# Two mirrored gathers summed in flight by the DMA, and row statistics, a scale and a power moved between engines

## The chip, the cores and the metric

One core of one Trainium2 chip runs the kernel. The metric is the device time of one launch in microseconds. The time before is the median of three runs.

## What is computed

The input gives 64 channels of 128 rows with 1024 positions each. Every channel goes through three stages: a diagonal state-space kernel that generates the rows `h`, an autocorrelation attention on the normalised rows, and a linear layer with mixed LoRA experts on the rows normalised again.

```python
h = _L0_tok_ref(L0_tok_log_dt, L0_tok_Lambda, x, 1024)
h = h + _L0_attn_ref(_layernorm(h, axis=-1))
h = h + _L0_ffn_ref(_layernorm(h, axis=-1), ...)
...
# attention, for one row x of length L = 1024
f = jnp.fft.rfft(xh, axis=-1)
corr = jnp.fft.irfft(f * jnp.conj(f), n=L, axis=-1)
weights, delay = jax.lax.top_k(corr, int(math.log(L)))     # 6 lags
tmp_corr = jax.nn.softmax(weights, axis=-1)
pattern = take_along_axis(xh, (arange(L) + delay) % L)
delays_agg = jnp.sum(pattern * tmp_corr[..., None], axis=-2)
...
# feed-forward
coeffs = softmax(mean(x) @ Wq.T @ lora_keys.T / sqrt(K))
out = x @ W_org.T + sum_e coeffs[e] * (x @ lora_down[e]) @ lora_up[e]
```

The autocorrelation of a real row is symmetric, so lag `l` and lag `L - l` have the same value. The six highest are therefore lag 0, three lags from 1 to 512, and the mirrors of the first two of them (a lag of 512 is its own mirror, and the third lag's mirror then takes its place).

## The kernel before

Three blocks follow one another. `tables` and `generate` make the rows `h` and store them in HBM (`k_rows`), up to about 300 us. `tower` then works through 64 tiles of 128 rows by 1024 positions. It is a software pipeline: step i handles tile i+3 in its first normalisation and folding, tile i+2 in the transform, the power and the choice of lags, tile i+1 in the summing of the gathers and the second normalisation, and tile i in the feed-forward products. The tile is meant where a number stands in brackets below. A loop of 29 rounds with two steps each makes up most of it. Each engine has its own program, written out by hand, and runs it strictly in that order; semaphores tie the engines together. `upto(engine, name, r, u, off)` waits until tile i+off has passed the point `name`.

In one step of the kernel before, the engines do this, in this order:

- **TensorE**: forward transform (2) into `fe`, line 1123; mean of the scores; down product (0), line 1099; two chunks of the base product; backward transform (2), line 1131, which waits for the transposed power `pT`; the other six base chunks, line 1106; eight transposes of the normalised tile (1), line 1137; LoRA up product (0), line 1114.
- **VectorE**: statistics of `kt` (3) with bn_stats; output of the tile before, line 975; gathers 0 and 1 times their weights onto `part_sum` (1), line 959; maximum of the scores; gather 2; reciprocal; low half of the power, `ph[:,1]`, line 993, which the DMA then transposes; gather 3; `hs`, the down product times the coefficients (0), line 1000; even folding (3), lines 1006 to 1013; low half of `hs`; gather 4 and with it `x2` (1), line 963, and its statistics; the correlation `cb` (2), its eight maxima, their indices, the six lags and values, which end in `vals_ready`, line 1048; low half of the folds `fh`; softmax weights `wf`; low half of the transposed tile and the score products.
- **ScalarE**: normalised `xn` (3), line 857; square of `fe`, line 862; exponent of the scores; high halves of power, `hs` and folds; copy of the odd part; normalised `x2n` (1); exponent of the correlation values; high half of the transposed tile, line 917; `part_sum` from `kb` (2), line 926, which ends in `acc0_done`.
- **GpSimd**: power of -0.5 and shift of the first normalisation (3); sum of the two squares, `pw` (2), line 816; odd folding (3), lines 820 to 827; power and shift of the second (1), lines 830 and 832; the addresses `idx` (2), line 840, after `vals_ready`; a drain; five indirect DMAs, line 843, each 128 rows of 4 KB from a doubled copy of the rows in HBM (`k_twice`).
- **SyncE** issues all other DMAs in a fixed order: `kt` (4), output, transposition `pT`, two copies to `k_twice` (3), transpositions `hT` and `foT`, and `kb` (3), line 781, which waits for `acc0_done` (2).

## Time and profile before

| | |
|---|---|
| median of 3 runs | 2235.45 us (2233.57 to 2239.88) |
| profiled execution: time, span | 2227.65 us, 2225.9 us |
| mean granted TensorE clock | 0.942 |
| TensorE matmul busy | 1863.2 us |
| VectorE busy | 1747.2 us |
| ScalarE busy | 880.3 us |
| GpSimd busy | 896.4 us |
| mean share of the 16 DMA engines while the loop runs (400 to 2100 us) | 0.7 |

Times in the views are microseconds from the start of the span, unless marked ns. An engine named with a q at its end (DVEq) is its queue: drains and semaphores. DVE is VectorE, ACT ScalarE, POOL GpSimd, PE TensorE, SP SyncE. The words "idle before, releaser" tell how long an engine stood idle ahead of an instruction and what ended that. The wait of an engine which is not on the path that sets the end costs nothing.

### The profile page before, as it was taken

How to read it: one execution, taken by the hardware profiler on the slowest of the kernel's cores; microseconds unless marked ns; L12 is line 12 of the kernel's file. 1: busy time of each engine (PE TensorE's matmuls, PEld its weight loads, DVE VectorE, ACT ScalarE, POOL GpSimd, SP SyncE). 2: the span in 40 equal slices, each digit the busy share in tenths (PEclk: the TensorE clock that was granted, in tenths of full speed). 3: DMA queues.
4: the chain of work that ended last, by engine and by line, in shares of the span. 5: the costliest groups of instructions: out<-in, count | busy, mean ns of one | idle time of the engine just before them, and what ended most of it. 6: DMA issues, size and time to landing. Idle time of an engine off the chain costs nothing.

```text
span 2225.9 us, 32317 instructions
## 1 busy us (share of the span) xinstructions
PE 1863.2 (84%) x9620; PEld 1031.6 (46%) x9620; DVE 1747.2 (78%) x3520; ACT 880.3 (40%) x2395; POOL 896.4 (40%) x913
## 2 busy tenths in 40 slices
PE   0477526999999999999998999999998999989999
PEld 0355413444444444444444454444444444444444
DVE  8999657788777778878877778878787777877873
ACT  6799733333333333333333333333333333333331
POOL 3000044444444444444444444444444444444431
PEclk9988857999999999999999999999999999999999
DMA  5377775677777766677777776667676776666662
GB/s 211 99 220 218 213 262 156 211 217 226 220 209 226 220 204 206 206 214 217 226 218 211 224 217 201 207 211 217 217 226 206 223 223 209 206 204 209 216 189 86
DMA packets 388360, 461.93 MB, mean 208 GB/s; under 512 B 280560, under 2 KB 280944, under 8 KB 388208
## 3 DMA queue, kind: packets, MB, share of 16 engines
q1 hardware_dynamic: 342256, 293.86, 44.8%
q0 software_dynamic: 46080, 167.79, 23.1%
q8 instruction: 10, 0.16, 0.0%
q14 instruction: 14, 0.11, 0.0%
HBM read 260.25 MB, written 134.22 MB: 177 GB/s over the span
## 4 chain that ended last, share of the span: by engine, by line
DMA 24%; DVE 19%; DVEq 18%; issue 11%; PE 6%; POOL 4%; POOLq 3%; ACT 1%; ACTq 0%; SPq 0%
DMA gb<-k_twice,idx 23%; DVE part_sum L959 5%; DVEq L960 4%; DVEq L1021 4%; PE acc L1106 4%; POOL gb L843 4%; POOLq L841 3%; DVEq L1008 3%; DVE ph L993 3%; DVE st L942 2%; DVEq L944 2%; DVE m L1029 2%; DVEq L1033 2%; DMA pT<-ph 1%; DVE fo L1012 1%
## 5 line engine op out<-in xcount | busy, mean ns | idle before, releaser
L1106 PE MATMUL acc<-w,xT 128*128 128x512 f16 x3072 | 709.6, 389 | 0.0
L1106 PEld LDWEIGHTS acc<-w,xT 128*128 128x128 f16 x3072 | 309.4, 101 | 371.7 <-issue 34.2
L959 DVE SCALAR_TENSOR_TENSOR part_sum<-gb,wfac,part_sum 128x1024 f32<-128x1024 f32 x256 | 377.3, 1474 | 131.0 <-DMA gb<-k_twice,idx 127.0
L843 POOL DMA_INDIRECT gb<-k_twice,idx x320 | 314.9, 984 | 154.2 <-issue 154.2
L1114 PE MATMUL acc<-u,hT 128*128 128x512 f16 x1536 | 342.0, 379 | 0.0
L1099 PE MATMUL hps<-d,xT 128*128 128x512 f16 x1536 | 341.9, 379 | 0.0
L1131 PE MATMUL fe<-inv,pT 128*128 128x258 f16 x768 | 129.0, 334 | 177.9 <-DMA pT<-ph 177.9
L1123 PE MATMUL fe<-fwd,foT 128*128 128x256 f16 x1536 | 185.4, 279 | 52.9 <-DMA foT<-fh 52.9
L1099 PEld LDWEIGHTS hps<-d,xT 128*128 128x128 f16 x1536 | 150.9, 101 | 166.5 <-issue 0.3
L1114 PEld LDWEIGHTS acc<-u,hT 128*128 128x128 f16 x1536 | 150.3, 98 | 167.1
L830 POOL TENSOR_TENSOR n<-c,mhalf 128x1 f32<-128x1 f32 x64 | 35.2, 550 | 468.9 <-DVEq L949 468.9
L857 ACT ACTIVATE xn<-kt,n 128x1024 f32<-128x1024 f32 x64 | 79.4, 1241 | 300.4 <-POOL n L810 300.4
L582 PE MATMUL ps_k<-wav,wp 128*128 128x256 f32 x512 | 136.6, 433 | 71.6 <-DVE wp L566 71.6
L1123 PEld LDWEIGHTS fe<-fwd,foT 128*128 128x128 f16 x1536 | 153.1, 100 | 89.1 <-issue 50.1
L1131 PEld LDWEIGHTS fe<-inv,pT 128*128 128x128 f16 x768 | 84.3, 115 | 228.9 <-issue 207.3
L917 ACT ACTIVATE xT<-tr 128x128 f16<-128x128 f32 x512 | 133.6, 292 | 114.5 <-PE acc L1106 99.3
L1080 DVE TENSOR_TENSOR xT<-tr,xT 128x512 f16<-128x512 f32 x128 | 88.5, 692 | 109.1 <-ACT xT L917 109.0
L877 ACT ACTIVATE hh<-hs 128x512 f16<-128x512 f32 x64 | 40.3, 630 | 327.7 <-DVE hs L1000 327.7
L840 POOL TENSOR_TENSOR idx<-lag,rowbase 128x5 uint32<-128x5 uint32 x64 | 75.6, 1180 | 221.2 <-DVEq L1048 221.2
L816 POOL TENSOR_TENSOR pw<-sq 128x512 f32<-128x512 f32 x64 | 96.4, 1507 | 155.4 <-ACT sq L862 155.4
L904 ACT ACTIVATE x2n<-x,n 128x1024 f32<-128x1024 f32 x64 | 79.4, 1240 | 200.7 <-POOL n L832 200.7
L582 PEld LDWEIGHTS ps_k<-wav,wp 128*128 128x128 f32 x512 | 111.4, 220 | 96.6 <-ACT kst L522 42.4
(180 smaller groups left out, 2643.2 us busy)
## 6 DMA issues: line engine op xcount, KB each, us to landing
k_twice<-kt SPq DMA_DIRECT2D x128, 512.0 KB, 3.6
k_rows<-kst SPq DMA_DIRECT2D x64, 512.0 KB, 6.4
kt<-k_rows SPq DMA_DIRECT2D x64, 512.0 KB, 10.3
kb<-k_rows SPq DMA_DIRECT2D x64, 512.0 KB, 8.3
out<-x SPq DMA_DIRECT2D x64, 512.0 KB, 9.4
gb<-k_twice,idx POOLq DMA_INDIRECT x320, 8.8
wa<-in_w_re SPq DMA_DIRECT2D x16, 256.0 KB, 2.8
wb<-in_w_im SPq DMA_DIRECT2D x16, 256.0 KB, 3.0
```

The source lines that it names most:

```text
L582: last = nc.tensor.matmul(ps[:, j, q * PART:(q + 1) * PART], wp[:, u, j, 2 * q:2 * q + 2].rearrange("p a c -> p (a c)"), wav[:, u, j], sta ...
L816: G.tensor_tensor(pw[:, :], sq[:, 0], sq[:, 1], ALU.add).then_inc(S["p_ready"], 1)
L843: G.indirect_dma_start(gb[:, s], None, twice[u % 2], bass.IndirectOffsetOnAxis(ap=idx[:, s:s + 1], axis=0)).then_inc(gathered[s], 16)
L917: last = A(xT[:, t, 0, c], tr[:, b, (c % 4) * P:(c % 4 + 1) * P], ACT.Copy, accum_out=xsum[:, c:c + 1])
L959: stt(part_sum[:, :], gb[:, s], wf[:, t, s:s + 1], part_sum[:, :], ALU.mult, ALU.add)
L960: dve.drain()
L1021: dve.drain()
L1099: m = mm(hps[:, :], x[:, a, c], d16[:, b, c], start=first, stop=last)
L1106: m = mm(acc[:, o], x[:, a, c], w16[:, b, c, o * 512:(o + 1) * 512], start=c == 0 and (a, b) == (0, 0), stop=False, skip_group_check=True)
L1114: m = mm(acc[:, o], hT[:, a, c], u16[:, b, c, o * 512:(o + 1) * 512], start=False, stop=c == RC - 1 and a == 1, skip_group_check=True)
L1123: m = mm(fe[:, part // 2, (part % 2) * Q:(part % 2 + 1) * Q], foT[:, a, 2 * part + c], fwd[:, b, 2 * part + c], start=c == 0 and (a, b) == ...
L1131: m = mm(fe[:, part, 0:MS], pT[:, a, 2 * part + c], inv[:, b, 2 * part + c], start=c == 0 and (a, b) == (0, 0), stop=c == 1 and a == 1)
```

## The change

- The five plain gathers become three (lags 0 to 2 of the list, into `gb[0]` to `gb[2]`). When gather 0 has landed, GpSimd issues a gather of its mirrored lag onto the same buffer, with an addition done by the DMA; the same for gather 1. The mirrored lag has the weight of its partner, so that VectorE sums three buffers instead of five: `gb[2]`, `gb[0]`, `gb[1]`, each at another place of its program than before.
- The drain between `idx` and the gathers becomes a semaphore wait. `max_index` is no longer followed by a drain, and the case of lag 512 is handled with predicated copies in place of products with masks.
- The statistics of the first normalisation leave VectorE. ScalarE sweeps the tile twice, a step earlier than before (tile i+4 in step i, between the copy of the odd part and `x2n`): a copy with a row sum, then, after GpSimd has made the negative mean, a square with a row sum. GpSimd makes mean, variance, power and shift from them with five small operations, ahead of `idx` in its order.
- `xn` moves on ScalarE from the head of the step to behind the high half of the power. `hs` is made by ScalarE as eight products of 128x64, each with its expert's coefficient, which VectorE makes with one more small operation.
- The power `pw` goes from GpSimd to VectorE. `part_sum` from `kb` goes ahead of the eight activations `xT` on ScalarE. SyncE's program is the same.

```diff
+GATHERS = 3
+LAGS = 5
...
+def scale1(r, u, off):
+    a = (u + off) % 2
+    upto(pool, "row_sum", r, u, off)
+    G.tensor_tensor(c1[:, a, 1:2], rows1[:, 0:1], per[:, 0:1], ALU.mult).then_inc(S["mean1"], 1)
+    upto(pool, "row_squares", r, u, off)
+    G.tensor_tensor(share[:, :], rows1[:, 1:2], per[:, 1:2], ALU.mult).then_inc(S["share1"], 1)
+    upto(pool, "share1", r, u, off)
+    G.tensor_tensor(c1[:, a, 0:1], share[:, :], per[:, 2:3], ALU.add).then_inc(S["stats1"], 1)
+    upto(pool, "stats1", r, u, off)
+    upto(pool, "kept1", r, u, off - 2)
+    G.tensor_tensor(n1[:, a, 0:1], c1[:, a, 0:1], mhalf[:, :], ALU.pow).then_inc(S["rstd1"], 1)
+    upto(pool, "rstd1", r, u, off)
+    G.tensor_tensor(n1[:, a, 1:2], c1[:, a, 1:2], n1[:, a, 0:1], ALU.mult).then_inc(S["norm1"], 1)
...
+def landed(s, r, u):
+    if isinstance(r, int):
+        pool.wait_ge(gathered[s], 16 * (2 * r + u + 3))
+    else:
+        pool.wait_ge(gathered[s], r * 32 + 16 * (u + 3))
...
-    if has(r, u, 2):
-        upto(pool, "p_hi", r, u, 1)
-        upto(pool, "p_lo", r, u, 1)
-        upto(pool, "sq_done", r, u, 2)
-        G.tensor_tensor(pw[:, :], sq[:, 0], sq[:, 1], ALU.add).then_inc(S["p_ready"], 1)
+    if at(r, u, FIRST):
+        scale1(r, u, 3)
...
+    if has(r, u, 4):
+        scale1(r, u, 4)
...
-        G.tensor_tensor(idx[:, :], lag[:, :], rowbase[:, :].broadcast_to([P, GATHERS]), ALU.add)
-        pool.drain()
+        G.tensor_tensor(idx[:, :], lag[:, :], rowbase[:, :].broadcast_to([P, LAGS]), ALU.add)\
+            .then_inc(S["idx_ready"], 1)
+        upto(pool, "idx_ready", r, u, 2)
+        pool.sem_inc(may_gather, 1)
         for s in range(GATHERS):
             G.indirect_dma_start(gb[:, s], None, twice[u % 2],
                                  bass.IndirectOffsetOnAxis(ap=idx[:, s:s + 1], axis=0)).then_inc(gathered[s], 16)
+        for s in range(2):
+            landed(s, r, u)
+            pool.sem_inc(may_gather, 1)
+            G.indirect_dma_start(gb[:, s], None, twice[u % 2],
+                                 bass.IndirectOffsetOnAxis(ap=idx[:, 3 + s:4 + s], axis=0),
+                                 compute_op=ALU.add).then_inc(mirrored[s], 16)
...
+def rows(r, u, off):
+    a = (u + off) % 2
+    dma_upto(act, k_loaded, r, u, off)
+    A(swept[:, :], kt[:, a], ACT.Copy, accum_out=rows1[:, 0:1]).then_inc(S["row_sum"], 1)
+    upto(act, "mean1", r, u, off)
+    A(swept[:, :], kt[:, a], ACT.Square, bias=c1[:, a, 1:2], accum_out=rows1[:, 1:2])\
+        .then_inc(S["row_squares"], 1)
...
-    if has(r, u, 3):
...
-        A(xn[:, :], kt[:, a], ACT.Identity, scale=n1[:, a, 0:1], bias=n1[:, a, 1:2]).then_inc(S["xn_ready"], 1)
+    if at(r, u, FIRST):
+        rows(r, u, 3)
...
+    if has(r, u, 3):
...
+        A(xn[:, :], kt[:, a], ACT.Identity, scale=n1[:, a, 0:1], bias=n1[:, a, 1:2]).then_inc(S["xn_ready"], 1)
...
+        upto(act, "coef_ready", r, u, 0)
+        upto(act, "down_done", r, u, 0)
+        for e in range(E):
+            last = A(hs[:, e * R:(e + 1) * R], hps[:, e * R:(e + 1) * R], ACT.Copy, scale=coef[:, e:e + 1])
+        last.then_inc(S["hs_ready"], 1)
...
+    if has(r, u, 4):
+        rows(r, u, 4)
...
+    if has(r, u, 2):
+        t = u % 2
+        upto(act, "x2_ready", r, u, 1)
+        upto(act, "wf_ready", r, u, 2)
+        dma_upto(act, base_loaded, r, u, 2)
+        A(part_sum[:, :], kb[:, :], ACT.Identity, scale=wf[:, t, 3:4], bias=wf[:, t, 4:5])\
+            .then_inc(S["acc0_done"], 1)
...
                 last = A(xT[:, t, 0, c], tr[:, b, (c % 4) * P:(c % 4 + 1) * P], ACT.Copy,
                          accum_out=xsum[:, c:c + 1])
             last.then_inc(S["xT_hi"], 1)
-    if has(r, u, 2):
...
-        A(part_sum[:, :], kb[:, :], ACT.Identity, scale=wf[:, t, 6:7], bias=wf[:, t, 7:8])\
-            .then_inc(S["acc0_done"], 1)
...
-def gather_sum(r, u, slots):
+def gather_sum(r, u, s):
...
+    arrived = gathered[s] if s == 2 else mirrored[s]
+    if isinstance(r, int):
+        dve.wait_ge(arrived, 16 * (2 * r + u + 2))
+    else:
+        dve.wait_ge(arrived, r * 32 + 16 * (u + 2))
+    if s != 1:
...
-    if has(r, u, 3):
-        a = (u + 3) % 2
-        dma_upto(dve, k_loaded, r, u, 3)
-        stats(kt[:, a], st, mv, c1[:, a], "stats1")
...
+    if has(r, u, 0):
+        upto(dve, "mean_done", r, u, 0)
+        V.tensor_reduce(soft[:, 0:1], mean[:, :], axis=AX, op=ALU.max)
+        dve.drain()
+        ts(soft[:, 1:2], soft[:, 0:1], -SCORE).then_inc(S["smax_done"], 1)
+    if has(r, u, 2):
+        upto(dve, "sq_done", r, u, 2)
+        V.tensor_tensor(pw[:, :], sq[:, 0], sq[:, 1], ALU.add).then_inc(S["p_ready"], 1)
+        V.tensor_copy(nk[:, :], n1[:, u % 2]).then_inc(S["kept1"], 1)
     if has(r, u, 1):
         upto(dve, "acc0_done", r, u, 1)
-        gather_sum(r, u, (0, 1))
...
-        gather_sum(r, u, (2,))
+        gather_sum(r, u, 2)
...
         V.reciprocal(soft[:, 3:4], soft[:, 2:3])
+        dve.drain()
+        ts(coef[:, :], ex8[:, :], soft[:, 3:4]).then_inc(S["coef_ready"], 1)
     if has(r, u, 2):
         upto(dve, "p_hi", r, u, 2)
         V.tensor_tensor(ph[:, 1], pw[:, :], ph[:, 0], ALU.subtract).then_inc(S["p_lo"], 1)
-    if has(r, u, 1):
-        gather_sum(r, u, (3,))
-    if has(r, u, 0):
-        dve.drain()
-        upto(dve, "h_hi", r, u, -1)
-        upto(dve, "down_done", r, u, 0)
-        stt(hs[:, :].rearrange("p (e r) -> p e r", e=E), hps[:, :].rearrange("p (e r) -> p e r", e=E),
-            soft[:, 3:4], ex8[:, :].unsqueeze(2).broadcast_to([P, E, R]), ALU.mult, ALU.mult)\
-            .then_inc(S["hs_ready"], 1)
...
+        V.tensor_tensor(fo[:, 1], lo, hi, ALU.subtract).then_inc(S["even_folded"], 1)
+    if has(r, u, 1):
+        gather_sum(r, u, 0)
     if has(r, u, 0):
-        dve.drain()
...
-        gather_sum(r, u, (4,))
+        gather_sum(r, u, 1)
...
-        V.max(m8[:, :], cb[:, 1:HALF + 1])
-        dve.drain()
-        V.max_index(i8[:, :], m8[:, :], cb[:, 1:HALF + 1])
-        dve.drain()
-        ts(lag[:, 0:3], i8[:, 0:3], 1.0, None, ALU.add)
-        ts(mir[:, :], i8[:, 0:3], -1.0, float(L - 1), ALU.mult, ALU.add)
+        V.max(best[:, 1], cb[:, 1:HALF + 1])
+        dve.drain()
+        V.max_index(i8[:, :], best[:, 1], cb[:, 1:HALF + 1])
+        V.tensor_copy(pick[:, 1, 0:3], best[:, 1, 0:3])
+        V.tensor_copy(pick[:, 1, 3:4], cb[:, 0:1])
+        ts(nv0[:, :], cb[:, 0:1], -1.0)
+        dve.drain()
         ts(own[:, :], i8[:, 0:2], float(HALF - 1), None, ALU.is_equal)
-        dve.drain()
-        ts(notown[:, :], own[:, :], -1.0, 1.0, ALU.mult, ALU.add)
-        dve.drain()
-        V.tensor_tensor(keep[:, 0:2], notown[:, :], mir[:, 0:2], ALU.mult)
-        V.tensor_tensor(keep[:, 2:4], notown[:, :], m8[:, 0:2], ALU.mult)
-        V.tensor_copy(val[:, 0:3], m8[:, 0:3])
-        V.tensor_copy(val[:, 5:6], cb[:, 0:1])
-        ts(nv0[:, :], cb[:, 0:1], -1.0)
-        dve.drain()
-        stt(lag[:, 3:5], own[:, :], mir[:, 2:3], keep[:, 0:2], ALU.mult, ALU.add)
-        stt(val[:, 3:5], own[:, :], m8[:, 2:3], keep[:, 2:4], ALU.mult, ALU.add)
+        V.tensor_copy(best[:, 0, 0:3], i8[:, 0:3])
+        V.tensor_copy(pick[:, 0, 0:3], i8[:, 0:3])
+        dve.drain()
+        V.copy_predicated(pick[:, :, 0:2], own[:, :].unsqueeze(1).broadcast_to([P, 2, 2]),
+                          best[:, :, 2:3].broadcast_to([P, 2, 2]))
+        V.copy_predicated(pick[:, :, 2], own[:, 0:1].broadcast_to([P, 2]), best[:, :, 0])
+        dve.drain()
+        V.copy_predicated(pick[:, :, 2], own[:, 1:2].broadcast_to([P, 2]), best[:, :, 1])
+        ts(lag[:, 3:5], pick[:, 0, 0:2], -1.0, float(L - 1), ALU.mult, ALU.add)
+        dve.drain()
+        ts(lag[:, 0:3], pick[:, 0, 0:3], 1.0, None, ALU.add)
         dve.drain().then_inc(S["vals_ready"], 1)
...
+        stt(wsum[:, 1:2], e4[:, 0:1], wsum[:, 0:1], e4[:, 1:2], ALU.add, ALU.add)
+        dve.drain()
+        V.reciprocal(rsum[:, 0:1], wsum[:, 1:2])
+        dve.drain()
+        V.tensor_tensor(rsum[:, 1:2], rsum[:, 0:1], nk[:, 0:1], ALU.mult)
+        dve.drain()
+        ts(wf[:, t, 0:3], e4[:, 0:3], rsum[:, 1:2])
+        ts(wf[:, t, 3:4], e4[:, 3:4], rsum[:, 1:2], 1.0, ALU.mult, ALU.add)
+        V.tensor_copy(wf[:, t, 4:5], nk[:, 1:2])
```

## Rows read from the trace of the kernel before

**Rows 1.** The page: busy time by engine; the chain by line.

```profile
PE 1863.2 (84%) x9620; PEld 1031.6 (46%) x9620; DVE 1747.2 (78%) x3520; ACT 880.3 (40%) x2395; POOL 896.4 (40%) x913
...
DMA gb<-k_twice,idx 23%; DVE part_sum L959 5%; DVEq L960 4%; DVEq L1021 4%; PE acc L1106 4%; POOL gb L843 4%; POOLq L841 3%; DVEq L1008 3%; DVE ph L993 3%; DVE st L942 2%; DVEq L944 2%; DVE m L1029 2%; DVEq L1033 2%; DMA pT<-ph 1%; DVE fo L1012 1%
```

**Rows 2.** Waits, 400 to 2100 us: total, times, longest.

```profile
PE fe L1131 <- DMA pT<-ph: 145.0, 58, 4.7
...
DVE part_sum L959 <- DMA gb<-k_twice,idx: 114.1, 108, 3.0
```

**Rows 3.** Line 963, same stretch: durations, first and last start.

```profile
L963 DVE SCALAR_TENSOR_TENSOR x<-gb,wfac,part_sum x58: 1276/1278/1280, 402.8 to 2075.0; 128x1024 f32<-128x1024 f32 x58
```

**Rows 4.** Timeline, 1000 to 1064 us: start, duration, engine, line.

```profile
999.06 1.04 POOL L843 DMA_INDIRECT gb<-k_twice,idx  x1 [1.20 <-issue]
...
1001.30 0.35 SPq L781 DMA_DIRECT2D kb<-k_rows  x1
...
1010.31 1.26 POOL L820 TENSOR_TENSOR odd<-xn 128x511 f32<-128x511 f32 x1
...
1010.91 1.75 DVE L959 SCALAR_TENSOR_TENSOR part_sum<-gb,wfac,part_sum 128x1024 f32<-128x1024 f32 x1 [2.34 <-DMA gb<-k_twice,idx]
...
1012.84 0.96 DVE L993 TENSOR_TENSOR ph<-pw,ph 128x512 f16<-128x512 f32 x1
...
1013.71 1.74 DVE L959 SCALAR_TENSOR_TENSOR part_sum<-gb,wfac,part_sum 128x1024 f32<-128x1024 f32 x1
...
1015.65 0.75 DVE L1000 SCALAR_TENSOR_TENSOR hs<-hps,soft,ex 128x512 f32<-128x512 f32 x1 [0.20 <-issue]
1016.32 0.68 DVE L1006 TENSOR_TENSOR evn<-xn 128x511 f32<-128x511 f32 x1
...
1018.74 1.28 DVE L963 SCALAR_TENSOR_TENSOR x<-gb,wfac,part_sum 128x1024 f32<-128x1024 f32 x1
...
1026.27 1.20 POOL L840 TENSOR_TENSOR idx<-lag,rowbase 128x5 uint32<-128x5 uint32 x1 [3.37 <-DVEq L1048]
...
1028.66 1.04 POOL L843 DMA_INDIRECT gb<-k_twice,idx  x1 [1.20 <-issue]
...
1032.52 0.35 SPq L781 DMA_DIRECT2D kb<-k_rows  x1
```

**Rows 5.** Chain that ended last: start and length of three third gathers' flights.

```profile
1001.66 9.22 DMA gb<-k_twice,idx
...
1031.25 8.44 DMA gb<-k_twice,idx
...
1060.25 9.13 DMA gb<-k_twice,idx
```

**Rows 6.** Line 843, 400 to 2100 us: flight times of all gathers.

```profile
DMA to landing us min/median/max: 5.9/8.8/12.2
```

**Rows 7.** Line 843, the gather issued at 999.06 us: its flight.

```profile
DMA to landing us min/median/max: 6.3/6.3/6.3
```

**Rows 8.** DMA queues, 400 to 2100 us: packets, MB, share of 16 engines.

```profile
q0 software_dynamic: 41724, 151.95, 27.5%
```

**Rows 9.** Windows: length, busy by engine, clock, DMA share, GB/s.

```profile
800.00:1200.00 400.00, 363.90 (x1936) 193.74 (x1934) 319.81 (x705) 137.75 (x373) 183.26 (x190) 0.97 0.71 217
999.00:1014.00 15.00, 14.59 (x81) 7.69 (x79) 10.68 (x18) 5.30 (x16) 11.13 (x11) 1.00 0.98 307
1014.00:1017.00 3.00, 0.00 (x0) 0.00 (x0) 2.80 (x4) 0.50 (x1) 0.37 (x1) 1.00 0.56 124
```

**Rows 10.** Groups by shape, 400 to 2100 us: busy us, mean ns.

```profile
L884 ACT ACTIVATE fh<-fo 128x1024 f16<-128x1024 f32 x58 | 61.3, 1057 | 55.4 <-DVEq L1014 55.4
...
L830 POOL TENSOR_TENSOR n<-c,mhalf 128x1 f32<-128x1 f32 x58 | 31.9, 549 | 414.2 <-DVEq L949 414.2
...
L832 POOL TENSOR_TENSOR n<-c,n 128x1 f32<-128x1 f32 x58 | 11.0, 189 | 4.5
```

**Rows 11.** Groups, first 400 us: one of the same kind.

```profile
L531 ACT ACTIVATE pr<-wb,s2b 128x64 f32<-128x64 f32 x512 | 123.8, 336 | 14.7 <-DVE s2b L548 14.7
```

93 lines of the change are left out of this document (36 added, 57 removed).

## The prediction

> **What bounds the kernel now.** I read the page first: VectorE is busy 78%, TensorE 84%, and in the chain that ended last no engine leads but the flight of the gathers, with VectorE's lines behind it [rows 1]. So a loop of dependences is to be looked for, not a full engine. The waits say the same: TensorE waits only for the transposed power (145.0 us over 58 tiles, 2.5 us each), VectorE only for gathers (114.1 us) [rows 2]. Line 963 runs once a tile: (2075.0 - 402.8)/57 = 29.34 us is the period [rows 3]. Of these TensorE works 363.9/400 x 29.34 = 26.7 us [rows 9]; that is the floor, 2.6 us lower.
>
> The timeline then gives the loop. I count from mark I, the start of `idx` (1026.27 in the tile shown, about 996.66 in the one before, which is 1.20 + 1.20 us ahead of the first gather) [rows 4]. `idx` 1.20, a gap of 1.20 and two more gathers at 1.3 us: the third gather is issued at I+5.0. Its flight is 9.22, 8.44 and 9.13 us in the three tiles shown [rows 5], a mean of 8.9. VectorE waits for exactly this one (2.34 us ahead of 1010.91) and from there is never idle for long: gather 2, `ph`, gather 3, `hs`, folds, gather 4 at 1018.74, statistics, correlation, lags, until I again: 1026.27 - 1010.91 = 15.36 us [rows 4]. Sum: 5.0 + 8.9 + 15.4 = 29.3, against 29.34; I carry 0.05 along. TensorE, its wait for `pT` included, follows this loop.
>
> **The change, step by step, on this loop.**
>
> 1. *Drain to semaphore.* The gap of 1.20 us between `idx` and the first gather [rows 4] is the only place where something could go. Between gathers the gap is 0.30, but there the set-up lies beside the gather ahead of it, which takes 1.0. Behind a wait it has no such cover, so I take 1.20 again: gain 0, at most 0.9. A mirrored gather, which stands behind a wait too, gets 1.20 as well.
> 2. *Third gather.* It stays third, at I+5.0. But `kb` is issued earlier, as `part_sum` no longer waits behind `xT`: weights are ready about 2.3 us after I (one small operation and drain more than before included), `part_sum` takes 1.3, `kb` goes at I+3.8, 1.4 us after the first gather. Before it was 1001.30 - 999.06 = 2.24 and 3.86 us after it, with flights of 9.22 and 8.44 [rows 4, 5]: 0.5 us of flight per us. The straight line gives 9.6, the nearer row 9.2; I take 9.5. Bounds: 8.4 and 9.8. The DMA engines are at 0.98 over that time [rows 9], so two gathers fewer behind it give little to one ahead of them.
> 3. *VectorE from the third gather to I.* Gone: gather 3 (1013.71 to 1015.65, 1.94) and `hs` (to 1016.32, 0.67). Added: gather 0 behind the folds, at the uncontended 1.28 plus drain, 1.4; the coefficients, a small operation with its drain, 0.25; the list of lags keeps four drained stages, +0.1. Less 0.1 for drains gone. 15.4 - 2.6 + 1.7 = 14.5 us. Bounds 14.0 (gather 2 and `ph` take 1.75 and 0.96 beside GpSimd's folding at 1010.31, 1.28 and 0.69 without) and 14.9 (all small operations 0.1 dearer). The statistics of `kt` (2.1 us) and two gather sums at the head of the step go too, but there VectorE then waits for the third gather: worth nothing. `pw` comes there, 0.7 to 1.0 us, in the same idle time.
> 4. *ScalarE.* Two sweeps at 1.06 to 1.24 us [rows 10] plus accumulator reads, and eight 128x64 products at 123.8/512 = 0.24 us [rows 11], 1.9 us: about 4.5 us a tile on an engine that is busy 10 of 29. `hs` is started with the coefficients, 2.3 us after the third gather, done at 4.3, its high half at 5.0; VectorE wants it at 6.2. Behind the sweeps stand `x2n` and the exponent; `x2n` comes some 1.5 us later, and TensorE is then still at the base chunks. `xn` comes at I+14.4 instead of I+10; GpSimd's folding starts there, where it started before (1010.31 is I+13.65).
> 5. *Row statistics ahead of `idx`.* GpSimd makes the mean only after the second normalisation's two operations, then ScalarE's square (1.3), then four small ones: 3 x 0.19 + 0.55 for the power [rows 10] + waits = 1.35. From VectorE's `stats2` this is 3.8 us; VectorE takes 4.1 from there to the lags. So `idx` is covered by 0.3 us. Without that cover it is on the loop.
> 6. *Mirrored gathers.* The first gather lands 6.3 us after its issue [rows 7], at I+8.7; mirror 0 is issued at I+9.9, mirror 1 at I+11.6. VectorE wants mirror 0 at 14.5 + 5.0 = I+19.5 (behind `ph` and the folds) and mirror 1 1.8 us later (one sum, 1.4, and the low half of `hs`), I+21.3. Mirror 1 thus may fly 9.7 us. All gathers: 5.9 to 12.2 us, median 8.8 [rows 6]. The DMA engines say more: they are full from 999 to 1014, and at 0.56 of the next 3 us [rows 9], so all eight transfers of 512 KB are through at about I+19. The change moves the same bytes and leaves no idle time ahead of that, so both mirrors are in by I+19 to 20 if an added transfer costs as much as a plain one. GpSimd is held up to I+12.6, and `odd` is queued behind that; it isn't wanted before I+14.4.
>
> Sum: 5.0 + 9.5 + 14.5 + 0.05 = 29.05 us a tile, 0.3 less. Some 62 of the 64 tiles run at this pace: 18 us off the profiled execution's 2227.65, so 2209; the median lies 7.8 above the profiled one: **2217 us**.
>
> The Trainium skill, page "DMA: Bandwidth & Descriptors", section "Anatomy of one DMA", puts a DMA issued from GpSimd at 2.0 us plus its bytes at 436 GB/s; for 512 KB that is an estimate of 3.2 us. No gather here flies under 5.9 [rows 6]. By the page's figure the mirrors would land some 6 us sooner than the loop needs; by the rows they are close to it.
>
> **Rivals.**
>
> *B, the loop opens further.* The drain's gap does go (0.9) and the flight of the third gather falls to 9.1, since two gathers less are queued. 29.05 - 1.3 = 27.75, 1.6 under today, 99 us: 2136. It needs TensorE to follow at 26.7, and its wait for `pT` to shrink. For it speaks that VectorE reaches its wait earlier; against it, the full DMA engines.
>
> *C, the added transfer is the new wait (slower).* An addition in flight must read the buffer too. One gather takes 27.5% of 1700 us by 290 gathers [rows 8] = 1.61 us of all 16 engines. If each mirror takes twice that, 3.2 us come onto full engines, and the last mirror lands at I+22.2. From the last gather sum to I: 1026.27 - 1018.74 = 7.5 [rows 4]. 22.2 + 7.5 + 0.05 = 29.75, 0.4 above today: +25 us, **2260**. It decides once mirror 1 lands after I+21.3. At the longest flight of before, 12.2 [rows 6], it lands at I+23.8: 31.35, +2.0 us a tile, 2359. For it: the serial order (land, then issue) has taken the place of five gathers side by side. Against it: what is shared is then lighter at the end. The transpositions of `pT` would share those engines as well.
> The Trainium skill, page "Collectives: The Full Stack", section "The bandwidth ceiling", says that an addition in the DMA costs no cycles of its own but needs two source reads, which halves the rate; that is this rival's doubling. By that rule the kernel comes out at 2260 and not at 2217; no row here has an adding transfer.
>
> *D, the statistics miss their cover.* If GpSimd's four products and sums take as long as its power, 0.55 instead of 0.19 [rows 10], the chain is 1.4 longer and `idx` starts 1.1 us late: 30.15, 0.8 over today: 2285, with `idx` waiting for the row sums. The cover of 0.3 is thin; but 0.19 is the mean of 58 records.
>
> *E, nothing happens.* The flight grows by as much as VectorE's chain shrinks (9.7 and 14.6, each within its bounds): 29.35, 2235.
>
> **How the numbers follow.** Forecast 0.40, its own range 2195 to 2235, which is half way to the bounds of steps 2 and 3 on either side; B 0.17 at 2136; C 0.28 at 2260 and beyond; D 0.07; E 0.08. What a measurement of this kernel tells from no change is 0.3%, 6.7 us. Faster: most of the forecast (0.29) and B (0.17), 0.46. The same: 0.09 of the forecast, E, and 0.02 of C: 0.17. Slower: C, D and 0.02 more: 0.37. The range goes from B's 2136 to short of C's upper end: 2130 to 2330.
>
> **What would show it.** Right: VectorE's wait stands at gather 2 alone, none at the mirrors; 14.5 us from there to `idx`; the third flight at 9.5; mirror 1 flies under 9.7. C: VectorE waits at the sums of gathers 0 or 1 for a DMA that only the mirrors make, and mirror 1 flies over 9.7. D: GpSimd's `idx` is released by its own chain, not by VectorE. B: the gap ahead of the first gather is 0.3. The forecast is wrong outright if TensorE's wait for `pT` grows by more than its 2.5 us, as a transposition queued behind adding transfers would make it.

## The result, and the profile after

| | before | after |
|---|---|---|
| median | 2234.5 us | 2281.9 us (4 runs, 2274.7 to 2288.4) |
| ratio | | 1.021, interval 1.017 to 1.026 |
| span of the profiled execution | 2225.9 us | 2286.6 us |
| mean granted TensorE clock | 0.942 | 0.931 |

The kernel became 2.1% slower, 47 us. The forecast was 2217 us and faster: wrong in direction. The time is inside the range.

The page of the changed kernel, against [rows 1]: busy time by engine, and the chain that ended last, by line.

```profile
PE 1888.1 (83%) x9620; PEld 1041.2 (46%) x9620; DVE 1542.7 (67%) x3264; ACT 1133.6 (50%) x3163; POOL 852.3 (37%) x1044
```

```profile
PE acc L1143 17%; DMA pT<-ph 11%; PE acc L1151 10%; DMA gb<-k_twice,idx 9%; PE fe L1160 5%; PE fe L1168 5%; DVE part_sum L1002 4%; DVEq L1042 2%; POOL gb L862 2%; ACT sq L890 2%; PE tr L1174 2%; DVE ph L1037 1%; DVEq L1003 1%; POOL idx L857
```

VectorE lost 205 us of work (1747.2 to 1542.7) and ScalarE took up 253, so the moves took place. Yet the chain changed hands: before it was the gathers' flight (23%), with `pT` at 1%; now TensorE's products lead, `pT` has 11% and the gathers 9%. The waits, against [rows 2] (400 to 2100 us: total, times, longest), are those of GpSimd's mirrors and of TensorE,

```profile
POOL gb L867 <- DMA gb<-k_twice,idx: 328.9, 107, 5.8
...
PE fe L1168 <- DMA pT<-ph: 175.2, 56, 5.0
```

and, in VectorE's own list:

```profile
DVE x L1014 <- PE acc L1151: 93.7, 56, 1.8
...
DVE cb L1060 <- ACT osb L929: 25.5, 32, 1.1
DVE part_sum L1002 <- DMA gb<-k_twice,idx: 21.6, 17, 1.9
...
DVE x L1006 <- DMA gb<-k_twice,idx: 4.0, 11, 0.6
```

TensorE's wait for `pT` rose from 2.5 to 3.1 us each. VectorE hardly waits for a gather any more (21.6 us over the stretch instead of 114.1), and for the last mirror only 4.0 us in all. Line 1006, the last sum, runs once a tile and answers to [rows 3]:

```profile
L1006 DVE SCALAR_TENSOR_TENSOR x<-gb,wfac,part_sum x56: 1275/1280/1286, 404.5 to 2071.1; 128x1024 f32<-128x1024 f32 x56
```

(2071.1 - 404.5)/55 = 30.30 us is the period, 0.96 more than 29.34; times 62 tiles that is 60 us, the difference of the two spans (60.7; the medians lie 47 us apart, as the profiled execution of the change was its longest and that of before a short one). The timeline of one tile, which answers to [rows 4] (start, duration, engine, line):

```profile
1019.49 1.20 POOL L857 TENSOR_TENSOR idx<-lag,rowbase 128x5 uint32<-128x5 uint32 x1 [0.36 <-DVEq L1083]
...
1030.02 1.57 POOL L867 DMA_INDIRECT gb<-k_twice,idx  x1 [4.92 <-DMA gb<-k_twice,idx]
...
1031.95 1.02 ACT L890 ACTIVATE sq<-fe 128x1024 f32<-128x1024 f32 x1 [5.57 <-PE fe L1160]
...
1032.57 1.55 POOL L867 DMA_INDIRECT gb<-k_twice,idx  x1 [0.97 <-DMA gb<-k_twice,idx]
...
1033.01 0.69 DVE L1025 TENSOR_TENSOR pw<-sq 128x512 f32<-128x512 f32 x1 [0.54 <-ACT sq L890]
...
1033.69 1.28 DVE L1002 SCALAR_TENSOR_TENSOR part_sum<-gb,wfac,part_sum 128x1024 f32<-128x1024 f32 x1
...
1034.33 1.23 ACT L907 ACTIVATE xn<-kt,n 128x1024 f32<-128x1024 f32 x1
...
1035.64 1.71 POOL L835 TENSOR_TENSOR odd<-xn 128x511 f32<-128x511 f32 x1 [1.52 <-ACT xn L907]
1036.14 1.76 DVE L1040 TENSOR_TENSOR evn<-xn 128x511 f32<-128x511 f32 x1
1036.32 2.31 SPq L758 DMA_TRANSPOSE pT<-ph  x1
...
1037.82 0.69 DVE L1041 COPY evn<-xn 128x2 f32<-128x2 f32 x1
...
1041.68 1.28 DVE L1006 SCALAR_TENSOR_TENSOR x<-gb,wfac,part_sum 128x1024 f32<-128x1024 f32 x1
...
1042.78 1.49 PE L1168 MATMUL fe<-inv,pT 128*128 128x258 f16 x12 [2.95 <-DMA pT<-ph]
...
1044.36 0.39 ACT L929 ACTIVATE osb<-fe 128x257 f32<-128x257 f32 x1 [3.42 <-PE fe L1168]
...
1045.04 0.43 DVE L1060 TENSOR_TENSOR cb<-fe,osb 128x257 f32<-128x257 f32 x1
...
1048.57 0.19 POOL L821 TENSOR_TENSOR n<-c,n 128x1 f32<-128x1 f32 x1
...
1049.10 1.20 POOL L857 TENSOR_TENSOR idx<-lag,rowbase 128x5 uint32<-128x5 uint32 x1 [0.34 <-DVEq L1083]
...
1051.12 1.08 POOL L862 DMA_INDIRECT gb<-k_twice,idx  x1 [0.83 <-POOL idx L857]
...
1052.95 0.37 SPq L784 DMA_DIRECT2D kb<-k_rows  x1
```

With I = 1019.49, the two mirrors are issued at I+10.5 and I+13.1 and the power's transposition at I+16.8. Their flights in that tile are, in this order (line 867 twice, then line 758; shortest, median, longest of the one record):

```profile
DMA to landing us min/median/max: 8.8/8.8/8.8
```

```profile
DMA to landing us min/median/max: 9.0/9.0/9.0
```

```profile
DMA to landing us min/median/max: 6.3/6.3/6.3
```

So the mirrors land at I+19.3 and I+22.1, and `pT` at 1042.6, I+23.1, 1.1 us behind the second mirror. Two circles carry this delay.

**The first runs through TensorE**, and the chain that ended last follows it in most tiles. Here it is for one turn, from one `pT` to the next (start, length, what; L1168 is the backward transform, L1143 the base chunks, L1151 the up product, L1160 the forward transform):

```profile
977.54 5.13 DMA pT<-ph
...
982.80 2.68 PE fe L1168 x12
985.48 8.24 PE acc L1143 x36
...
994.60 5.18 PE acc L1151 x24
999.78 2.63 PE fe L1160 x24
...
1002.50 1.03 ACT sq L890
...
1004.32 1.19 DVE part_sum L1002
...
1005.96 0.69 DVE ph L1037
...
1006.74 5.42 DMA pT<-ph
```

A late `pT` makes the backward transform late, and with it the base chunks, the up product and the next forward transform. ScalarE squares that one at I+12.5 in the tile above (1031.95), where it was I+10.9 before; `pw` comes at I+13.5, and `pT` goes no sooner. TensorE stands idle nowhere in the stretch but ahead of the backward transform: 3.1 us a tile, and 359.42/400 x 30.30 = 27.2 us of work, against 2.5 and 26.7 before. So of the 0.96 us more, some 0.6 are the wait and 0.4 to 0.5 are the same products at a lower granted clock (0.95 after and 0.97 before, in the window row below and in [rows 9]). From 900 to 1300 us the trace shows it fall from 2.4 to 1.2 GHz ten times, each time within 1.6 us of the start of a backward transform, behind a wait of 2.0 to 4.6 us for `pT`.

**The second is the old one, through VectorE.** In the tile above VectorE works without a wait from the sum of gather 2 (1033.69) to the lags, 15.4 us to `idx`. Its `cb` starts at 1045.04, 0.3 us after `osb` was there (1044.36 + 0.39); in 32 of the 56 tiles `cb` does wait for `osb` (25.5 us in all). So the period is not set in one place.

All flights of `pT` over the stretch, after,

```profile
DMA to landing us min/median/max: 3.1/5.8/7.0
```

and before (line 755):

```profile
DMA to landing us min/median/max: 3.0/3.1/3.8
```

The gathers' queue, against [rows 8] (packets, MB, share of 16 engines), and the window, against [rows 9]:

```profile
q0 software_dynamic: 40423, 147.17, 34.9%
```

```profile
800.00:1200.00 400.00, 359.42 (x1885) 190.51 (x1886) 267.45 (x648) 186.68 (x528) 170.93 (x216) 0.95 0.80 208
```

Fewer bytes in fewer tiles took a larger share: 34.9% x 1700 us / 280 gathers = 2.12 us of all 16 engines each, against 1.61. If the three plain ones cost 1.61 still, an adding one costs (5 x 2.12 - 3 x 1.61)/2 = 2.9 us, **1.8 times** a plain one, as an estimate. The packets say the same directly: in the trace most packets of 4096 bytes of a plain gather hold their DMA engine for 159 ns, and most of an adding one for 328. The DMA share went from 0.71 to 0.80.

### The profile page after: what moved, and what is told of

Read it like the earlier page. It is cut to its first block, busy times and chain, and to the rows that moved or that the text cites. A ratio compares the mean times of both kernels' runs of the same rounds, so it can differ in the third digit from the quotient of the medians.

```text
span 2286.6 us, 32704 instructions
## 1 busy us (share of the span) xinstructions
PE 1888.1 (83%) x9620; PEld 1041.2 (46%) x9620; DVE 1542.7 (67%) x3264; ACT 1133.6 (50%) x3163; POOL 852.3 (37%) x1044
## 3 DMA queue, kind: packets, MB, share of 16 engines
q0 software_dynamic: 46080, 167.79, 29.6%
## 4 chain that ended last, share of the span: by engine, by line
PE 38%; DMA 21%; DVE 11%; DVEq 6%; issue 4%; POOL 3%; ACT 3%; POOLq 0%; SPq 0%; ACTq 0%
PE acc L1143 17%; DMA pT<-ph 11%; PE acc L1151 10%; DMA gb<-k_twice,idx 9%; PE fe L1160 5%; PE fe L1168 5%; DVE part_sum L1002 4%; DVEq L1042 2%; POOL gb L862 2%; ACT sq L890 2%; PE tr L1174 2%; DVE ph L1037 1%; DVEq L1003 1%; POOL idx L857 1%; DVEq L1055 1%
## 5 line engine op out<-in xcount | busy, mean ns | idle before, releaser
L1143 PE MATMUL acc<-w,xT 128*128 128x512 f16 x3072 | 725.4, 395 | 0.0
L1143 PEld LDWEIGHTS acc<-w,xT 128*128 128x128 f16 x3072 | 314.1, 102 | 384.3 <-issue 54.6
L867 POOL DMA_INDIRECT gb<-k_twice,idx x128 | 203.3, 1588 | 380.4 <-DMA gb<-k_twice,idx 365.9
L1151 PE MATMUL acc<-u,hT 128*128 128x512 f16 x1536 | 342.0, 379 | 0.0
L1168 PE MATMUL fe<-inv,pT 128*128 128x258 f16 x768 | 140.1, 354 | 217.9 <-DMA pT<-ph 217.9
L890 ACT ACTIVATE sq<-fe 128x1024 f32<-128x1024 f32 x64 | 65.5, 1024 | 345.0 <-PE fe L1160 345.0
L862 POOL DMA_INDIRECT gb<-k_twice,idx x192 | 197.3, 1027 | 92.3 <-POOL idx L857 52.1
L1151 PEld LDWEIGHTS acc<-u,hT 128*128 128x128 f16 x1536 | 150.3, 98 | 167.0
L1160 PE MATMUL fe<-fwd,foT 128*128 128x256 f16 x1536 | 184.7, 279 | 48.4 <-DMA foT<-fh 48.4
L1168 PEld LDWEIGHTS fe<-inv,pT 128*128 128x128 f16 x768 | 89.1, 121 | 273.0 <-issue 247.2
L1002 DVE SCALAR_TENSOR_TENSOR part_sum<-gb,wfac,part_sum 128x1024 f32<-128x1024 f32 x128 | 171.1, 1336 | 37.0 <-DMA gb<-k_twice,idx 36.9
L1160 PEld LDWEIGHTS fe<-fwd,foT 128*128 128x128 f16 x1536 | 153.0, 100 | 83.5 <-issue 50.1
L914 ACT ACTIVATE hs<-hps,coef 128x64 f32<-128x64 f32 x512 | 112.0, 330 | 134.1 <-PE hps L1136 89.8
L1014 DVE SCALAR_TENSOR_TENSOR x<-acc,scale,x 128x1024 f32<-128x1024 f32 x64 | 82.1, 1283 | 114.3 <-PE acc L1151 114.3
L958 ACT ACTIVATE part_sum<-kb,wfac 128x1024 f32<-128x1024 f32 x64 | 79.4, 1241 | 139.4 <-issue 75.1
```

Source lines behind the costliest of these rows:

```text
L862: G.indirect_dma_start(gb[:, s], None, twice[u % 2], bass.IndirectOffsetOnAxis(ap=idx[:, s:s + 1], axis=0)).then_inc(gathered[s], 16)
L867: G.indirect_dma_start(gb[:, s], None, twice[u % 2], bass.IndirectOffsetOnAxis(ap=idx[:, 3 + s:4 + s], axis=0), compute_op=ALU.add).then_i ...
L890: A(sq[:, :, :], fe[:, :, :], ACT.Square, scale=1.0 / 32).then_inc(S["sq_done"], 1)
L914: last = A(hs[:, e * R:(e + 1) * R], hps[:, e * R:(e + 1) * R], ACT.Copy, scale=coef[:, e:e + 1])
L1002: stt(part_sum[:, :], gb[:, s], wf[:, t, s:s + 1], part_sum[:, :], ALU.mult, ALU.add)
L1143: m = mm(acc[:, o], x[:, a, c], w16[:, b, c, o * 512:(o + 1) * 512], start=c == 0 and (a, b) == (0, 0), stop=False, skip_group_check=True)
```

## The experiments

Letters S, R and the like are those of the expectations quoted. Times of the kernel before beside the three batches: 2233.8, 2232.0 and 2236.3 us.

**1. Mirrors not added.** Two of the lags are missing from the sum; all else is the changed kernel.

```diff
-                                             compute_op=ALU.add).then_inc(mirrored[s], 16)
+                                             ).then_inc(mirrored[s], 16)
```

> The changed kernel, but the two mirrored gathers overwrite their buffer in place of being added to it (so lags 0 and 1 of the list are left out of the sum). Same waits, same number of transfers, same order; only the addition is gone. Theory S (the addition's double read slows what shares the DMA engines, the transposition of the power above all, and so TensorE's loop): flight of pT falls from 5.8 us (median) to 3.5 to 4.5, gathers on the software queue from 34.9% of the engines to about 27%, time 2225 to 2250 us. Theory W (what costs is the wait for the landing before the issue, which puts two gathers late in the step): pT stays at 5 us or more, time 2270 to 2285. Theory M (the moves between engines cost, not the gathers): 2275 to 2285.

Measured: 2231.2 us, ratio to before 0.998 (0.996 to 0.999). The addition alone is worth 51 us. The last sum's row (period (2079.6 - 402.9)/57 = 29.42) and the flights of the mirrors and of `pT`:

```profile
L1005 DVE SCALAR_TENSOR_TENSOR x<-gb,wfac,part_sum x58: 1275/1279/1280, 402.9 to 2079.6; 128x1024 f32<-128x1024 f32 x58
```

```profile
L867 POOL DMA_INDIRECT gb<-k_twice,idx x116: 932/943/1841, 421.0 to 2100.0; - x116
...
DMA to landing us min/median/max: 4.5/6.1/7.9
```

```profile
DMA to landing us min/median/max: 3.1/3.1/5.3
```

The queue's row is

```profile
q0 software_dynamic: 41502, 151.15, 26.1%
```

for 288 gathers, 1.54 us each; with that as the price of a plain one, an adding one comes to (5 x 2.12 - 3 x 1.54)/2 = 3.0 us. The same transfers, issued at the same offsets, now fly 6.1 us (8.7, from 6.8 to 10.0, when they add) and `pT` is back to 3.1. A mirror also takes GpSimd 0.94 us to issue and 1.57 us when it adds. This settles that the loss against before sits in the addition, as theory S had it.

Where the 0.9 us a tile go, by means over the stretch: in run 1 the sum of gather 2 starts at I+14.8, the last sum 7.2 us later, `cb` 3.3 after that and `idx` 4.1 after that. In the change it is I+14.5, 8.0, 3.8 and 4.1. The 0.8 us between the sums are VectorE's folds, which meet GpSimd's: `xn` starts at I+14.7 and not I+13.5, because the square ahead of it is as late. The 0.4 ahead of `cb` is TensorE. The run shows a second thing: even with a free addition the forecast's 18 us aren't there.

**2. Mirrors left out.** Three gathers only; two lags are missing.

```diff
-                    for s in range(2):
-                        landed(s, r, u)
-                        ...
-                        G.indirect_dma_start(gb[:, s], None, twice[u % 2], ...
...
-                arrived = gathered[s] if s == 2 else mirrored[s]
+                arrived = gathered[s]
```

> The changed kernel without the two mirrored gathers (two lags are left out of the sum); VectorE waits for the plain gathers. Everything else of the change is there. S and W: pT back at 3.0 to 3.3 us, TensorE's wait for it at most 1.5 us a tile, time 2140 to 2200. M: folding of both engines at the same time and the sweeps ahead of idx stay, so the time stays above 2240 although 1 MB a tile less is moved.

Measured: 2221.1 us, ratio 0.994 (0.992 to 0.996), between the two expectations, so that both numbers missed. Without two of its five gathers the kernel wins only 10 us more than with plain ones: their load isn't the bound as long as they don't add, and the rest of the loop keeps it at 29.3 us.

**3. Five plain gathers, all the moves.** The mirrors go back to gathers 3 and 4, summed by VectorE as before.

```diff
-GATHERS = 3
+GATHERS = 5
...
+                if has(r, u, 1):
+                    upto(dve, "acc0_done", r, u, 1)
+                    gather_sum(r, u, 0)
+                    gather_sum(r, u, 1)
...
```

> The changed kernel with the five plain gathers of before in place of three and two mirrored ones; sums 0 and 1 stand behind the output on VectorE, 2 to 4 where the change has its three. All moves between engines stay. S and W: pT at 3.0 to 3.5 us, time 2190 to 2235. M: 2260 to 2290.

Measured: 2287.1 us, ratio 1.022 (1.020 to 1.025), inside theory M's range. The moves alone, in before's order of sums, cost 53 us. `pT` flies 3.1 us and `cb` never waits for TensorE, so it isn't the transposition here. The gathers' loop itself is longer: the third gather flies 10.4 us in the mean instead of 8.9, with `kb` issued earlier and two more plain gathers behind it, and the sum of gather 2 starts at I+15.1 instead of I+13.9. From there to `idx` it is 15.2 us (15.4 before): what `hs` gave back, the folds beside GpSimd's took (even fold 1.75 us).

**4. The mirrors alone.** The kernel before, with two adding gathers and none of the moves.

```diff
-GATHERS = 5
+GATHERS = 3
...
+                    for s in range(2):
+                        ...
+                        G.indirect_dma_start(gb[:, s], None, twice[u % 2], ..., compute_op=ALU.add)
```

> The kernel before with the mirrored gathers alone (three plain, two added; sums of 2, 0 and 1 where before had 2, 3 and 4, none at the head of the step); a row whose best lag is 512 gets another weight for one of its lags. Drain, statistics, power and hs as before. S and W: pT above 5 us, time 2265 to 2310; GpSimd's power for the first normalisation now waits behind the mirrored gathers too, 3 us later than before. M: 2225 to 2240.

Measured: 2435.8 us, ratio 1.090 (1.087 to 1.092), above all expectations. `pT` flies 3.1 us (median; 4.2 at most) and not above 5, as it is issued at I+20.2, only 1.1 us before the last mirror lands. The wait (total, times, longest):

```profile
ACT xn L869 <- POOL n L813: 446.2, 53, 11.2
```

GpSimd holds each mirror until a plain gather has landed, and the first normalisation's power is queued behind them: `xn` waits 8.4 us a tile. This is what the moves of the change are for: the row statistics ahead of `idx` and the power on VectorE free GpSimd's queue. The moves alone cost 53 us, the mirrors alone 202, both together 47.

**5. The power first.** `ph`'s low half, which lets `pT` go, ahead of the sum of gather 2.

```diff
+                if has(r, u, 2):
+                    upto(dve, "p_hi", r, u, 2)
+                    V.tensor_tensor(ph[:, 1], pw[:, :], ph[:, 0], ALU.subtract).then_inc(S["p_lo"], 1)
                 if has(r, u, 1):
                     upto(dve, "acc0_done", r, u, 1)
                     gather_sum(r, u, 2)
```

> The changed kernel; on VectorE the low half of the power (which releases the transposition pT) stands ahead of the sum of gather 2, not behind it. That takes 1.28 us and the coefficients' 0.5 us out of TensorE's loop (forward, square, power, pT, backward, base, transposes, up) and leaves the gathers' loop as it is. Theory S (the added mirrors stretch pT to 5.8 us, so that TensorE's loop sets the pace): TensorE's wait for pT falls from 3.1 to about 1.5 us a tile and the time to 2225 to 2250, the pace of the kernel with mirrors that are not added (2231). Theory G (the gathers' own loop sets it, late mirrors included): 2275 to 2285, nothing gained.

Measured: 2305.5 us, ratio 1.037 (1.030 to 1.044), 24 us slower than the change instead of faster. My number was wrong and the reason is instructive. In one tile (start, duration) `pT` leaves 3.3 us earlier than in the tile above, at I+13.5 (I = 1025.26),

```profile
1025.26 1.20 POOL L857 TENSOR_TENSOR idx<-lag,rowbase 128x5 uint32<-128x5 uint32 x1 [0.36 <-DVEq L1083]
...
1038.16 1.90 POOL L867 DMA_INDIRECT gb<-k_twice,idx  x1 [0.93 <-DMA gb<-k_twice,idx]
1038.73 2.06 SPq L758 DMA_TRANSPOSE pT<-ph  x1
```

and the flights of that mirror and that `pT` are

```profile
DMA to landing us min/median/max: 8.8/8.8/8.8
```

```profile
DMA to landing us min/median/max: 7.7/7.7/7.7
```

so the mirror lands at I+21.7 and `pT` at I+21.2; the gain of an earlier issue is mostly eaten by a longer flight (median 7.2 us), and in one tile both land at I+25. In this run most transpositions that are issued while a mirror flies end about 1 us behind it (37 of 55 within 0.8 to 1.1), and a few ahead of it.

**6. The base row later.** `part_sum`, which lets `kb` go, back behind the high half of `xT` in ScalarE's step, as before the change.

```diff
-                    A(part_sum[:, :], kb[:, :], ACT.Identity, scale=wf[:, t, 3:4], bias=wf[:, t, 4:5])
...
                         last.then_inc(S["xT_hi"], 1)
+                    A(part_sum[:, :], kb[:, :], ACT.Identity, scale=wf[:, t, 3:4], bias=wf[:, t, 4:5])
```

> The changed kernel with part_sum from kb behind the eight xT activations on ScalarE again, so that kb and kt are issued 2 us later, as before. Theory K (kb and kt among the first gathers lengthen their flights: first gather 7.5 us where it was 6.3, second 8.8 for 6.5): flights of the three plain gathers fall to about 6.5, 7 and 8.5 us, mirrors are issued 1 us earlier, time 20 to 40 us less than 2282 as far as the gathers' loop is in it. Rival: flights stay, because the added mirrors' load is what fills the engines, or the flights fall and the time stays at 2275 to 2285, because TensorE's loop sets it.

Measured: 2266.1 us, ratio 1.015 (1.013 to 1.018). 16 of the 47 us come back, a little less than theory K's 20: the first gathers land sooner (the mirrors are issued at about I+10.0 and I+12.1), but `pT` still lands at about I+22.8 and flies 5.9 us.

**7. The normalised tile first.** `xn` at the head of ScalarE's step, against the late folds.

```diff
                 if at(r, u, FIRST):
                     rows(r, u, 3)
+                if has(r, u, 3):
+                    ...
+                    A(xn[:, :], kt[:, a], ACT.Identity, ...).then_inc(S["xn_ready"], 1)
```

> The changed kernel with xn at the head of ScalarE's step again, where its statistics have long been ready. GpSimd can fold as soon as the second mirror is issued and VectorE's folding no longer meets it: the folding on VectorE takes 1.8 us as before in place of 3.6. Theory G (gathers' loop, with VectorE's 15.4 us in it): 1 to 1.5 us less in that chain, time 2220 to 2250. Theory S alone (TensorE's loop): the chain gets shorter but pT and its wait stay, time 2265 to 2285.

Measured: 2301.2 us, ratio 1.031 (1.028 to 1.034), above both expectations. GpSimd's folding, now early, lies beside VectorE's third sum and power instead of beside its folding; `pT` goes at I+18.5 to 20.7 instead of I+17.1. It still lands at I+23, with flights of 3.1 to 4.3 us: a transposition issued two microseconds later lands at the same time.

**8. Five plain gathers in another order.** All moves, no addition, and VectorE's step in the order: folds, output, maximum, power, coefficients, sums 0 to 3, low half of `hs`, sum 4; `xn` first on ScalarE.

```diff
+                if has(r, u, 3):
+                    upto(dve, "xn_ready", r, u, 3)
+                    V.tensor_tensor(evn[:, 1:HALF], ...)
+                    ...
                 if has(r, u, -1):
                     upto(dve, "acc_done", r, u, -1)
...
+                    V.tensor_tensor(ph[:, 1], pw[:, :], ph[:, 0], ALU.subtract).then_inc(S["p_lo"], 1)
+                    ...
+                if has(r, u, 1):
+                    upto(dve, "acc0_done", r, u, 1)
+                    gather_sum(r, u, 0)
+                    gather_sum(r, u, 1)
+                    ...
```

> Five plain gathers with all moves of the change, and VectorE's order made for them: xn at the head of ScalarE's step; on VectorE the folding first, then the output, maximum, power, low half of the power, coefficients, sums 0, 1, 2, 3, low half of hs, sum 4. Nothing in TensorE's loop waits for a gather, and between the landing of the last gather (18.3 us after idx) and the next idx stand 8 us of VectorE. If the loops are understood: the gathers' loop at 26.5 to 27.5 us, TensorE's at 26.7 to 27.5, time 2100 to 2160. If the moves themselves cost (folding on both engines, sweeps ahead of idx): 2200 to 2290.

Measured: **2175.5 us**, ratio 0.975 (0.973 to 0.978): faster than both kernels, by 57 us (2232.0 beside it) and 106. It is short of the number expected, as VectorE becomes the chain. The page, and the last sum's row:

```profile
DVE part_sum L997 14%; ACT xT L962 6%; DVEq L1053 5%; DVEq L1025 3%; DVE fo L1013 3%; DVEq L1009 2%; DVE fh L1084 2%; DVE i L1064 2%; DVE evn L1007 2%; PE acc L1141 2%; DVE ph L1034 2%; DVE best L1061 2%; DVE st L979 2%; DVE fo L1014 2%; AC
```

```profile
L1001 DVE SCALAR_TENSOR_TENSOR x<-gb,wfac,part_sum x60: 1276/1279/1280, 402.3 to 2082.8; 128x1024 f32<-128x1024 f32 x60
```

The folds lie under TensorE's products, `pT` goes out at I+14.7, the last gather lands at about I+16.8, and VectorE runs from I+15.0 through the five sums, with the low half of `hs` ahead of the last, without a wait. TensorE's granted clock is 0.99 over the stretch. The period is (2082.8 - 402.3)/59 = 28.48.

**9 and 10. The mirrors in that order, added and not added.** Run 9 is the changed kernel with run 8's order; run 10 is run 9 without the addition (two lags missing).

```diff
# run 9, VectorE's step of the changed kernel
+                # the folds
                 if has(r, u, -1):
                     upto(dve, "acc_done", r, u, -1)
...
-                    gather_sum(r, u, 2)
...
                     V.tensor_tensor(ph[:, 1], pw[:, :], ph[:, 0], ALU.subtract).then_inc(S["p_lo"], 1)
+                    ...
+                    gather_sum(r, u, 2)
                 if has(r, u, 1):
                     gather_sum(r, u, 0)
# run 10, besides
-                                             compute_op=ALU.add).then_inc(mirrored[s], 16)
+                                             ).then_inc(mirrored[s], 16)
```

> The changed kernel with e8's order of the steps on VectorE and with the normalised tile first in ScalarE's step; the two mirrored gathers are still added in flight. Theory S (the addition loads the DMA engines and so stretches pT and the mirrors themselves): pT, issued near I+14.5, flies 6 to 8 us, mirror 1, issued at about I+12.5, lands at I+21.5 to 22.5; from the start of the last gather sum to the next idx e8 has 28.4 - 20.7 = 7.7 us, so the period is 29.2 to 30.2 us and the time 2220 to 2280. Rival R (the addition only hurt because the folds collided and VectorE ran late; in the better order it is covered): pT may stretch, but the period stays at 28.4 to 28.8, the time at 2165 to 2200.

> The kernel of e9 with one thing changed: the two mirrored gathers overwrite and do not add, so two of the lags are missing from the result. Same transfers, same order, same waits. Theory S: pT back to 3 to 4 us, mirror 1 lands at about I+20, the period at 28.3 to 28.6, the time 2160 to 2190, so 50 us or more below e9. Rival R: within 15 us of e9. If e10 lies above e8's 2175, the serial issue behind the landed gathers costs something by itself.

Measured: 2291.9 us (ratio 1.024, 1.020 to 1.028) with the addition, above theory S's range, and 2183.8 us (0.975, 0.971 to 0.979) without, inside it. The rival, that a better order would cover the addition, falls: it costs 108 us here, twice as much as in the change's own order. Run 10 lies 8 us above run 8; its four times reach from 2175 to 2194, so whether the serial issue costs something is not settled. The gathers' queue of run 9 and of run 10:

```profile
q0 software_dynamic: 40169, 146.27, 35.6%
```

```profile
q0 software_dynamic: 42480, 154.68, 29.1%
```

2.16 and 1.68 us a gather; an adding one costs (5 x 2.16 - 3 x 1.68)/2 = 2.9 us once more.

Run 10 has a surprise, against theory S as I wrote it: its `pT` flies 5.6 us (median) and not 3 to 4, with no addition anywhere. From 900 to 1300 us, where it goes at I+13.6 to 14.4, it flies 6.2 to 8.9 us and lands 0.1 to 1.2 us behind mirror 1; where it goes at I+17.8, 3.1 to 3.5 us. So what stretches it is a gather in flight, not the addition as such; the addition makes the gathers long, and they end late.

**11. The order alone.** The kernel before, with sums 0 to 3 behind the folds and nothing moved between engines.

```diff
-                    gather_sum(r, u, (0, 1))
...
-                    gather_sum(r, u, (2,))
...
-                    gather_sum(r, u, (3,))
...
                     dve.drain().then_inc(S["even_folded"], 1)
+                if has(r, u, 1):
+                    upto(dve, "acc0_done", r, u, 1)
+                    gather_sum(r, u, (0, 1, 2, 3))
```

> The kernel before with nothing changed but the place of three steps on VectorE: the sums of gathers 0, 1, 2 and 3 all stand behind the folds. Rival O (e8's gain is the order alone): 2160 to 2200. Theory M (the order pays only once the row statistics, the LoRA scale and the power have moved): the statistics of kt hold VectorE 2.1 us at the head of the step, the normalised tile is ready at I+10 and the fold can't run before I+14; four sums of 1.35 us and the low half of hs put the last sum at about I+22.5, against I+22.1 before, so the period is 29.5 to 30.5 us and the time 2230 to 2300.

Measured: 2364.9 us, ratio 1.057 (1.055 to 1.060). Theory M in direction, with a cost above its number: the statistics of `kt` hold the head of VectorE's step, `xn` is there at I+9.4 and the power at I+13.7, so the folds (they stand behind the power and `hs`) start at I+15.5, the four sums at I+17.7 and the last at I+23.8; `cb` follows at I+27.1 and the period is 31.4. The moves in the old order cost 53 us (run 3), an order close to run 8's without the moves 129, and both together gain 57. Which of the moves run 8 needs was not split up.

The runs in one table; means over the 14 tiles from 900 to 1300 us, of the issue plus the flight of each (median for the flight); the last gather is mirror 1 where there are mirrors:

| run | last gather lands | `pT` issued | `pT` flies | `pT` lands | time, us |
|---|---|---|---|---|---|
| before | I+18.6 | I+16.9 | 3.1 | I+20.1 | 2234 |
| change | I+21.8 | I+17.1 | 5.8 | I+22.9 | 2282 |
| 1, not added | I+18.9 | I+17.6 | 3.1 | I+21.1 | 2231 |
| 7, `pT` later | I+21.8 | I+19.4 | 3.5 | I+22.9 | 2301 |
| 5, `pT` earlier | I+22.1 | I+14.8 | 7.2 | I+22.4 | 2305 |
| 8, five plain | I+16.7 | I+14.8 | 4.0 | I+18.8 | 2175 |

In the changed kernel `pT` lands 1.01 to 1.08 us behind mirror 1 in each of the 55 whole tiles from 400 to 2100 us. The packets in the trace show why. `pT` is 1024 packets of 256 bytes, which take 1.4 us together when nothing is in their way. In the change 45% of them (median; 52% at most) run before the mirror's last packet is through, and the last one always ends 0.87 to 0.91 us after it. So the rest wait for the gather's end, and a packet takes its 18 ns as before. Only where it is issued within some 2 us of the last gather's landing does it fly its 3.1. In run 5, where it leaves earliest, a few land ahead of the mirror by up to 2.3 us, and there the mirror lands late.

## Why the prediction was wrong, step by step

**What bounds the kernel, and the loop.** The reading of before held: the gathers' loop set 29.3 us. What it lacked was a circle beside it. I left TensorE and `pT` out of the sum with the remark that they follow the loop, and gave that no number. They had room in two places. VectorE waited 2.0 us a tile for gathers (114.1 us over 58 tiles), 1.1 of it for gather 2, ahead of the `ph` that lets `pT` go. And `pT` landed at I+20.1, with some 2.5 us of transform and copy behind it, while `cb` was wanted at I+25.2: a slack of some 2.5 us. The adding mirrors made `pT` fly 2.7 us longer and land 2.8 later, more than either. The term that this needed, what the mirrors do to `pT`, stood at nothing.

**Step 1, drain to semaphore.** Gain 0, bound 0.9. Measured: the gap ahead of the first gather is 0.83 in place of 1.20, so 0.37 us, inside the bound. Ahead of a mirror it is nearly 1 us.

**Step 2, third gather.** Issued at I+4.7 (the 0.37 shows), `kb` at I+3.8 as worked out; flights of 9.3 us (median; 8.4 to 10.9) against 9.5. Right. The price of the earlier `kb` was even underestimated elsewhere: it makes gathers 0 and 1 fly 7.7 and 9.1 us (medians) instead of 6.3 and 7.1, and so holds back the mirrors that wait for them. Run 6 prices it at 16 us.

**Step 3, VectorE from third gather to I.** Predicted 14.5, bounds 14.0 to 14.9; in the tile shown 1049.10 - 1033.69 = 15.4. This term was mis-sized by 0.9 us; over the stretch it is 15.8 in the mean, 0.4 of it the wait for `osb`. In run 1, with nothing added, the same fold still takes 1.21 us (median), which is part of why that run stands at 2231 and not at 2217; the rest of that gap wasn't split up. The even fold took 1.76 us and its copy 0.69; before, the fold was 0.68 in [rows 4], and the copy's median was 0.16. GpSimd's odd fold (1035.64, 1.71) runs at the same time on the same tile. The Trainium skill, page "SBUF — State Buffer", section "Who interferes with whom", says that the port pair which VectorE and GpSimd share is an exclusive lock, and that a VectorE instruction with two SBUF inputs contends with a GpSimd instruction that reads SBUF. The rows agree: GpSimd's fold ends at 1037.35, and VectorE's, 0.68 long by itself, at 1037.90, 0.55 later; GpSimd's own, 1.26 long in [rows 4], took 1.71 and had started beside VectorE's `ph`. Steps 3 and 4 each had the fact: "`xn` comes at I+14.4 instead of I+10; GpSimd's folding starts there" was written down, and its price for VectorE, which [rows 4] shows at gather 2 and `ph`, was taken off at the one place and not put on at the other.

**Step 4, ScalarE.** The work came out right: 253 us over 64 tiles is 4.0 us a tile. `xn` starts at I+14.8, as worked out. But it is 1.23 us long, and GpSimd's folding, which the step let start with it at I+14.4, started behind it at I+16.2 (1035.64), just ahead of VectorE's at I+16.7. That slip of 1.8 us put the first and longest operation of GpSimd's folding beside VectorE's.

**Step 5, statistics ahead of `idx`.** Cover predicted 0.3 us. GpSimd's last operation ends at 1048.57 + 0.19 = 1048.76, `idx` starts at 1049.10: 0.34. Right, and rival D fell: from `cb` to `idx` it is 4.05 to 4.11 us in every tile, so `idx` never waited for the row sums.

**Step 6, the mirrors: this step failed.** It put both mirrors at I+19 to 20 "if an added transfer costs as much as a plain one". It costs 1.8 times as much; the last lands at I+22.1, for which rival C had I+22.2. They were issued later too, at I+10.5 and I+13.1 instead of I+9.9 and I+11.6. And the step asked only who sums them: VectorE, which wanted the last at I+21.3 and came at I+22.2, waits 4.0 us in the whole stretch. What the step gave no price is a transfer that has nothing to do with the mirrors: `pT` flew 5.8 us instead of 3.1. Through it TensorE is late, its clock lower, the square and `xn` late, and VectorE's folds collide.

**Rival C** had the doubling, the landing and the direction right, and 2260 near 2282: with plain transfers (run 1) the last mirror lands at I+18.9, with adding ones at I+21.8, 2.9 us later against C's 3.2. It had the wrong wait. Its signs, VectorE waiting at the sums of gathers 0 or 1 and a flight over 9.7 us, came out as 4.0 us in all at the last sum and a median flight of 8.7. That its time lies near is in part luck. The last sentence of the forecast named what did happen, a transposition behind adding transfers, and gave it no price of its own and no chance; its sign, a wait for `pT` longer by more than 2.5 us, was not met either, as the wait grew by 0.6 and the rest of the delay moved into the whole step. A price after the fact, as an estimate: the landing at I+22.2, `pT` 1.1 behind it, 0.1 to TensorE's start, 1.6 + 0.4 for transform and copy, 0.1 to `cb` and 4.1 from there to `idx` make 29.6, where 30.3 was measured; VectorE's folds and TensorE's clock are not in it.

The Trainium skill, page "Collectives: The Full Stack", section "The bandwidth ceiling", says of the addition in a ReduceScatter that it needs two source reads, and that the rate is half a copy's. The trace of the change agrees: 328 ns for a packet against 159, and 2.9 to 3.0 us of the DMA engines for a gather against run 1's 1.54. The flight grows by less, 8.7 us against run 1's 6.1. No row of before spoke against it, as none had an adding transfer; 0.28 was too little for it.

**Rivals B and E.** B falls: the gap opened by 0.37 and the third flight didn't shorten. E's 2235 is near what run 1 gives (2231), without the addition.

**The chances.** Their sum for "the same" is off: 0.09 of the forecast, E's 0.08 and 0.02 of C make 0.19 and not 0.17, which leaves 0.35 and not 0.37 for slower. The forecast's own side got the most weight, and slower came true.

**What stays open.** Run 1 shows that the addition costs the 51 us. That most of them pass through `pT` and TensorE is read from the traces; no run held `pT` back from the mirrors and left all else. A version in which the mirrors are issued only once `pT` has landed wasn't tried, nor one of run 8 with an earlier `foT`. Why a good half of `pT`'s packets wait for the gather's end, no run shows.

## What to carry to other kernels

An addition that the DMA makes isn't free: it took 1.28 us of work off VectorE and cost some 1.4 us more of all DMA engines, and the wait behind it came out at another transfer, which reads and writes nothing of the gathers'. For every transfer that gets longer or later, list all other transfers then in flight and who waits for each, and price that, before asking whether its own reader can wait. And when a step moves to a new time, price what it runs beside there, not only what it stops running beside.

## What the runs showed of the hardware

- An adding indirect gather of 512 KB takes GpSimd 1.57 us to issue, a plain one 0.94. In the 16 DMA engines it takes 2.9 to 3.0 us (an estimate from the queue's share) against 1.5 to 1.7, and a packet of 4096 bytes 328 ns against 159.
- A transposition by DMA that flies 3.1 us with no gather in flight (run 2) ends about 1 us behind an adding gather that is in flight, in all 55 tiles of the change. It flew up to 16.4 us beside two of them (run 9, one tile, in which mirror 1 flew 17.0).
- VectorE's fold of 128x511 takes 0.68 us, and 1.76 us while GpSimd folds the same tile.
- TensorE's granted clock was 0.97 over the stretch before, 0.95 in the change and 0.99 in run 8. In that order TensorE waited 2.5, 3.1 and 1.1 us a tile for `pT`.
